# GpSimd makes the LayerNorm shift; first LayerNorm of the second stage in place; four state buffers for the scans; other slots

**Trace summary.** One profiled execution on the slowest core, in us unless ns is written; L12 is line 12 of the kernel. 1 busy time (PEld: TensorE's weight loads), 2 busy tenths in 40 slices (PEclk: granted clock), 3 DMA queues, 4 the chain that ended last, 5 costly groups with the idle time before them and its releaser, 6 DMA issues. The chain is left out here.

```text
span 3002.6 us, 38407 instructions
## 1 busy us (share of the span) xinstructions
PE 2711.7 (90%) x13060; PEld 2073.9 (69%) x13060; DVE 2403.5 (80%) x2643; ACT 1534.0 (51%) x2392; POOL 1843.4 (61%) x984
## 2 busy tenths in 40 slices
PE   5899999999997976999999999999999999999978
PEld 4677787777776654676676776766766767667666
DVE  6888888888887179788788797887887978878892
ACT  3122212212221466757767667577576675775861
POOL 3333233333333078778788787887787877877890
PEclk8899999999999988999999999999999999999989
DMA  3000000000000111111021021010210210101100
GB/s 125 8 28 15 14 14 28 14 14 28 14 15 7 42 64 64 47 31 57 22 79 57 22 79 50 29 58 22 78 58 22 78 50 29 64 20 65 57 15 14
DMA packets 58240, 120.12 MB, mean 40 GB/s; under 512 B 8018, under 2 KB 35668, under 8 KB 58068
## 3 DMA queue, kind: packets, MB, share of 16 engines
q1 hardware_dynamic: 57268, 116.85, 11.2%
q10 hardware_dynamic: 800, 1.08, 0.1%
HBM read 100.62 MB, written 17.30 MB: 39 GB/s over the span
## 5 line engine op out<-in xcount | busy, mean ns | idle before, releaser
L1457 POOL TENSOR_TENSOR drive<-b_all,du 128x1024 f32<-128x1024 f32 x512 | 1236.7, 2430 | 292.2 <-DVE state L1698 281.2
L1698 DVE TENSOR_TENSOR_SCAN state<-pd,drive 128x1024 f32<-128x1024 f32 x512 | 1157.5, 2279 | 242.9 <-ACT pd L1248 99.3
L1248 ACT ACTIVATE pd<-delta,a_neg 128x511 f32<-128x511 f32 x1024 | 659.2, 681 | 254.3 <-DVE state L1698 254.1
L789 PE MATMUL py<-ident,state 128*128 128x128 f32 x4096 | 537.4, 282 | 116.4 <-DVE state L1698 87.5
L789 PEld LDWEIGHTS py<-ident,state 128*128 128x128 f32 x4096 | 481.6, 146 | 226.4 <-DVE state L1698 106.6
L1416 POOL TENSOR_TENSOR prod<-prod 128x512 f32<-128x512 f32 x128 | 236.1, 1869 | 477.9 <-DVE prod L1615 477.9
L956 PE MATMUL pm<-xh,w_dt 128*128 128x512 f32 x512 | 232.8, 599 | 26.7 <-ACT xh L1281 26.7
L1207 ACT COPY quarters_in<-pc 128x512 f32<-128x512 f32 x64 | 37.5, 585 | 411.7 <-PE pc L658 411.7
L926 PE MATMUL pm<-m_hidden,tap_diag 128*128 128x512 f32 x512 | 227.7, 592 | 0.0
L956 PEld LDWEIGHTS pm<-xh,w_dt 128*128 128x128 f32 x512 | 95.3, 191 | 129.5 <-issue 127.1
L1073 PE MATMUL pm<-wd,m_hidden 128*128 128x256 f32 x768 | 179.2, 393 | 1.1 <-DVE m_hidden L1742 1.1
(11 more groups left out here) (165 smaller groups left out, 4840.0 us busy)
## 6 DMA issues: line engine op xcount, KB each, us to landing
b_all<-b_mid SPq DMA_DIRECT2D x128, 512.0 KB, 6.0
x_in<-in_L_attn_a_x SPq DMA_DIRECT2D x16, 512.0 KB, 4.0
x_mid<-x_res SPq DMA_DIRECT2D x16, 512.0 KB, 2.9
x_front<-x_mid SPq DMA_DIRECT2D x16, 512.0 KB, 4.5
x_back<-x_mid SPq DMA_DIRECT2D x16, 512.0 KB, 4.2
out_x<-x_back SPq DMA_DIRECT2D x16, 512.0 KB, 3.2
tap_diag<-in_L_attn_a_filter_time ACTq DMA_DIRECT2D x1, 1024.0 KB, 6.7
hidden<-in_L_attn_b_W_in SPq DMA_DIRECT2D x1, 1024.0 KB, 4.8
```

What stands on the lines that cost most here:

```text
L789: mm = nc.tensor.matmul(ps_y[:, t * P:(t + 1) * P], state[u % STATES][:, j, t * P:(t + 1) * P], ident[:], start=(g == 0 and j == 0 and t = ...
L1248: e = nc.scalar.activation(decay[u % 2][:, j, 1:], delta[:, k, 1:], ACT.Exp, scale=a_neg[:, k, n:n + 1])
L1457: nc.gpsimd.tensor_tensor(drive[u % DRIVES][:], b_all[:, g * GN:(g + 1) * GN, :], du[:, k, :].unsqueeze(1).to_broadcast([P, GN, L]), ALU.m ...
L1698: nc.vector.tensor_tensor_scan(state[u % STATES][:].rearrange("p g n -> p (g n)"), decay[u % 2][:].rearrange("p g n -> p (g n)"), drive[u ...
```

**Old kernel.**

| what | value |
|---|---|
| time, median of 3 runs | 3003.37 us (3002.7 to 3005.11) |
| profiled execution | 3004.35 us, its span 3002.6 us |
| mean granted TensorE clock | 0.962 of full speed |
| TensorE busy | 2711.7 us, 90% of the span |
| VectorE busy | 2403.5 us, 80% |
| GpSimd busy | 1843.4 us, 61% |
| ScalarE busy | 1534.0 us, 51% |
| drive (L1457, GpSimd) | 512 of 2430 ns mean |
| scan (L1698, VectorE) | 512 of 2279 ns mean |

**Reference program.**

```
x: 16 x 512 x 256, f32
x = x + hyena(layernorm(x))        # two long convolutions through FFTs       } first stage
x = x + ffn(layernorm(x))          # silu(gate) * up, down; 768 hidden        }
x = x + mamba(layernorm(x))        # see below                                } second stage
x = x + ffn(layernorm(x))          # the same weights                         }

def layernorm(x): return (x - mean) / sqrt(var + 1e-5)

def mamba(x):
    xh, z = split(x @ W_in + b_in)                 # 512 channels each
    xh = silu(causal_conv(xh, 4 taps) + conv_b)
    Bmat = xh @ W_x[:, 16:] + b_x[16:]             # 16 states
    delta = softplus(xh @ W_dt + b_dt)
    h[t] = exp(delta[t] * A) * h[t-1] + delta[t] * xh[t] * Bmat[t]   # 512 channels x 16 states
    y = h.sum(states) + xh * D
    return (y * silu(z)) @ W_out + b_out
```

**Modification.** There are three parts. The shift (minus mean times reciprocal deviation) of all LayerNorms in both stages is now made by GpSimd right behind its power, and the factor -0.5 gives the mean its sign; VectorE loses its shift and the wait before it. `x_front` is gone: the rows are loaded to `x_norm` and normalized in place, so the load is issued after the rows of B have been stored and the second LayerNorm's transpose of an earlier block is done; for block 1 the load moves from slot 18 of the front to behind `keep_b(0, 0)`. The states get four buffers. The slot tables of the second stage and of the front, the order of PSUM banks and the waits that go with it are new; the tables of the first stage are unchanged.

```diff
-STATES = 3
+STATES = 4
 POOL1_AT = dict(scale0=-28, combine=(7, 36), residual=(39, 39, 42, 47), scale1=53)
...
-FRONT_SP = dict(load=5, second=18, rows=95)
+FRONT_SP = dict(load=7, second=18, rows=95)
...
-POOL_AT = dict(scale0=-29, fix=(-5, -3, 0, 7), du=(-2, -2, 9, 14), scale1=47, gate_y=(21, 28, 32, 40))
-DVE_AT = dict(moment0=-32, shift0=-30, pads=-25, delta=(-6, -3, 1, 10), skip=(11, 21, 30, 38), residual=(39, 40, 41, 43), moment1=44,
-              shift1=45, hidden=(61, 61, 62, 62, 63, 63), residual4=(66, 68, 69, 69), lost=(-9, -6, -2, 3), split=(-26, 49))
+POOL_AT = dict(scale0=-26, fix=(-6, -3, 2, 7), du=(-2, -1, 11, 18), scale1=45, gate_y=(16, 24, 33, 40))
+DVE_AT = dict(moment0=-32, shift0=-28, pads=-24, delta=(-6, -3, 1, 8), skip=(13, 21, 30, 38), residual=(39, 40, 40, 43), moment1=43,
+              shift1=48, hidden=(61, 61, 62, 62, 63, 63), residual4=(66, 66, 68, 69), lost=(-9, -5, -2, 3), split=(-26, 50))
...
-            nc.vector.tensor_scalar(moments[:, :, 0:1], merged[:, :, 0:1], 0.5, None, ALU.mult).then_inc(done, 1)
+            nc.vector.tensor_scalar(moments[:, :, 0:1], merged[:, :, 0:1], -0.5, None, ALU.mult).then_inc(done, 1)
...
-        def row_scale(moments):
-
-            return nc.gpsimd.tensor_tensor(moments[:, :, 2:3], moments[:, :, 1:2], neg_half[:].unsqueeze(2), ALU.pow)
+        def scale_and_shift(pool, moments, shift, scaled, shifted, count):
+
+            nc.gpsimd.tensor_tensor(moments[:, :, 2:3], moments[:, :, 1:2], neg_half[:].unsqueeze(2), ALU.pow).then_inc(scaled, 1)
+            pool.wait_ge(scaled, count + 1)
+            nc.gpsimd.tensor_tensor(shift, moments[:, :, 0:1], moments[:, :, 2:3], ALU.mult).then_inc(shifted, 1)
...
-            x_front = sb("x_front", [P, TT, D], F32, work)
...
-            in_bank = (1, 2, 0, 1, 0, 1, 2, 1)
-            conv_bank = (2, 0, 1, 1)
+            in_bank = (2, 0, 1, 2, 1, 2, 0, 2)
+            conv_bank = (0, 1, 2, 2)
...
-                    if enters and not (isinstance(b, int) and b == B - 2):
-                        sp.wait_ge(ln_normed[0], (b + 2) * TT)
-                        sp.dma_start(x_front[:], src[b + 2]).then_inc(xf_loaded, 16)
                     if settles:
                         sp.wait_ge(out_stored[p], half * 16)
                         sp.dma_start(x_back[p][:], src[b]).then_inc(xb_loaded[p], 16)
                     if enters:
                         keep_b(b + 1, 1 - p)
+                        if not at(b, B - 2):
+                            if not at(b, 0):
+                                sp.wait_ge(ln_turned[1], (b + 2) * KD - 2 * KD)
+                            sp.dma_start(x_norm[:], src[b + 2]).then_inc(xf_loaded, 16)
                         for g in range(NG):
                             sp.wait_ge(drive_ready, b * UNITS + UNITS - NG + g + 1)
                             spread_b(1 - p, g)
...
-                    if s == FRONT_SP["second"]:
-                        sp.wait_ge(ln_normed[0], TT)
-                        sp.dma_start(x_front[:], src[1]).then_inc(xf_loaded, 16)
                     if s == FRONT_SP["rows"]:
                         keep_b(0, 0)
+                        sp.dma_start(x_norm[:], src[1]).then_inc(xf_loaded, 16)
                         for g in range(NG):
                             spread_b(0, g)
...
-                def ln_shift(b, w):
-                    dve.wait_ge(ln_rstd[w], b + 1)
-                    nc.vector.scalar_tensor_tensor(shift[:, w], moments[:, w, :, 0:1], -1.0, moments[:, w, :, 2:3],
-                                                   ALU.mult, ALU.mult).then_inc(ln_shifted[w], 1)
```

More of the change, by code:

```diff
@@ L55 @@
                spec1=(29, 32), out=(16, 38), gate0=(23, 25), gate1=(46, 47), hidden=(57, 58, 61, 62, 67, 68), residual4=(83, 96))
[L56 to L63, removed]
@@ L76 @@
-POOL_AT = dict(scale0=-29, fix=(-5, -3, 0, 7), du=(-2, -2, 9, 14), scale1=47, gate_y=(21, 28, 32, 40))
-DVE_AT = dict(moment0=-32, shift0=-30, pads=-25, delta=(-6, -3, 1, 10), skip=(11, 21, 30, 38), residual=(39, 40, 41, 43), moment1=44,
-              shift1=45, hidden=(61, 61, 62, 62, 63, 63), residual4=(66, 68, 69, 69), lost=(-9, -6, -2, 3), split=(-26, 49))
+SETUP_PE = dict(filt=(-47, -25), ffn=(5, 7, 10, 12, 16, 16, 16, 18, 19, 20, 20))
+SETUP_ACT = dict(odd=(-44, -21), repeat=(-17, 19), wp=(-40, -37), ffn=(7, 8, 9, 10, 12, 13, 14, 17, 17, 20, 21), w_in=24)
@@ new lines @@
+SETUP_POOL = dict(taps=23)
+SETUP_DVE = dict(fold=(-35, -19), join=(-23, -10), wp=(-32, -32), scale=(2, 3, 14), ffn=(7, 8, 8, 9, 16, 16, 17, 18), w_in=37)
+LAST_AT = (0, 0, 0, 0, 0, 0, 0, 0, 0, 0, 3, 10, 15, 17, 19, 20, 20, 20, 22, 27, 30, 31, 31, 36, 37, 40, 44, 47, 48, 52, 52, 52,
+           54, 54, 56, 56, 57, 57, 57, 57, 58, 59, 60, 63, 67, 68, 70, 72, 74, 79, 80, 81, 82, 83, 85, 86, 87, 88, 89, 89, 90, 91,
+           92, 93, 94, 94, 94, 94, 94, 94, 94, 94, 94, 94, 94, 94, 94, 94, 94, 94, 94, 94, 94, 94, 94, 94, 94, 94, 94, 94, 94, 94,
+           94, 94, 94, 94)
@@ new lines @@
+FRONT_SP = dict(load=7, second=18, rows=95)
+FRONT_PE = dict(turn0=18, in_=(19, 27, 35, 38, 38, 43, 43, 43), conv=(43, 48, 49, 53), step=(56, 79, 82, 88), b=79)
+FRONT_ACT = dict(apply0=14, turned0=14, put_in=(22, 27, 35, 36, 37, 41, 44, 44), put_conv=(44, 44, 44, 47), silu=55, pre=(57, 74, 79),
+                 b=78, exp=(57, 78, 79), onep=(64, 78, 80), log=(78, 79, 80))
+FRONT_POOL = dict(scale0=47, fix=(71, 72), du=(76, 76))
+FRONT_DVE = dict(moment0=1, shift0=1, pads=18, split0=11, lost=(75, 76, 78), delta=(78, 82))
@@ new lines @@
+PE_AT = dict(turn0=-28, in_=(-26, -25, -25, -24, -23, -23, -23, -22), conv=(-21, -21, -19, -17), step=(-14, -11, -7, -2), b=-9,
+             z=(10, 20, 28, 36), out=(38, 38, 38, 41), turn1=47, gate=(49, 50, 55, 55, 56, 56), up=(57, 59, 59, 60, 62, 62),
+             down=(63, 63, 64, 65))
+ACT_AT = dict(apply0=-26, turned0=-26, put_in=(-23, -22, -22, -22, -21, -21, -19, -19), put_conv=(-16, -16, -15, -12), silu=-12,
+              pre=(-9, -8, -2, 1), b=-5, exp=(-9, -6, -2, 2), log=(-7, -4, -1, 4), copy=(9, 19, 26, 33), apply1=46, turned1=50,
+              gate=(53, 53, 58, 58, 60, 60), silu_g=61, onep=(-9, -5, -1, 4))
@@ L246, in build @@
         with work:
-            x_front = sb("x_front", [P, TT, D], F32, work)
+            x_norm = sb("m_norm", [P, TT, D], F32, work)
             x_back = [sb(f"x_back{p}", [P, TT, D], F32, work) for p in range(2)]
-            x_norm = sb("m_norm", [P, TT, D], F32, work)
             xt_parts = [sb(f"m_xt_{part}", [P, KD, L], F32R, work) for part in ("hi", "lo")]
@@ L329, in pipeline @@
                 sweep(B + 1, 1, B // 2, (2,))
-            down_bank = (0, 1, 2, 0)
-            out_bank = (1, 2, 0, 2)
-            in_bank = (1, 2, 0, 1, 0, 1, 2, 1)
-            conv_bank = (2, 0, 1, 1)
[L335 to L340, removed]
+            down_bank = (1, 2, 0, 1)
+            out_bank = (2, 0, 1, 0)
+            in_bank = (2, 0, 1, 2, 1, 2, 0, 2)
+            conv_bank = (0, 1, 2, 2)
+            gate_bank = (0, 1, 2, 0, 2, 0)
+            step_bank = (2, 1, 2, 0)
+            up_bank = (1, 0, 1, 2, 1, 2)
+            z_bank = (1, 0, 0, 2)
+            turn_bank = ((0, 1), (0, 1))
+            b_bank = 1
             def pipeline_a(eng, part_a, setup_a, front):
@@ L475, in front @@
                             sp.wait_ge(x_stored[q], 16)
-                        sp.dma_start(x_front[:], src[0]).then_inc(xf_loaded, 16)
+                        sp.dma_start(x_norm[:], src[0]).then_inc(xf_loaded, 16)
                         for q in range(2):
                             sp.dma_start(x_back[q][:], src[q]).then_inc(xb_loaded[q], 16)
-                    if s == FRONT_SP["second"]:
-                        sp.wait_ge(ln_normed[0], TT)
-                        sp.dma_start(x_front[:], src[1]).then_inc(xf_loaded, 16)
                     if s == FRONT_SP["rows"]:
                         keep_b(0, 0)
+                        sp.dma_start(x_norm[:], src[1]).then_inc(xf_loaded, 16)
                         for g in range(NG):
@@ L805, in turn_y @@
                     elif k == 2:
-                        if at(b, 15):
-                            pe.wait_ge(gate_put, 89)
+                        if at(b, 0):
+                            pe.wait_ge(y_skipped, 2)
                         else:
-                            pe.wait_ge(abs_put, (b + 1) * KI + 3)
+                            pe.wait_ge(hid_ready, (b - 1) * KH + 2)
                     elif k == 3:
                         if at(b, 0):
-                            pe.wait_ge(y_skipped, 3)
+                            pe.wait_ge(abs_put, 7)
                         else:
@@ L948, in steps @@
                             pe.wait_ge(conv_put, 1)
-                        elif at(b, 1):
-                            pe.wait_ge(y_skipped, 2)
                         else:
-                            pe.wait_ge(hid_ready, (b - 2) * KH + 4)
+                            pe.wait_ge(y_skipped, (b - 1) * KI + 3)
```

(32 more changed lines are left out.)

**Predicted.** TensorE was taken to set the pace in both stages. From 3003.4 us, 16 for the blocks and 2 for the first stage came off and 3 at the junction went on: 2988 us, range 2970 to 3004.

**After the run.** The kernel now needs 1.7% less time.

The kernel after the change takes 2953.16 us (median of 4 runs, 2950.44 to 2953.85) against 3003.28 us: a ratio of 0.983, 95% interval 0.9813 to 0.9847. It is 50 us faster, where 2988 us had been predicted and 2970 us was the low end of the range.

The account below looks back on a forecast made before the run.

Parts of the forecast that it names:

- What bounds the kernel: TensorE, with 25 to 28 us idle per 400.: Both stages: TensorE sets the pace, busy 375.2 us of 400 in the second and 372.2 in the first.
- The change leaves TensorE's matmuls as they are, so it can only win from their idle time.: Both stages: matmuls stay, so gain comes only from the 25 to 28 us per 400 in which TensorE idles.
- Fourth buffer and shift together return 1.0 us per block, 16 us in all; the shift, 1.2 us each at two per block, is only a side gain.: Second-stage blocks: fourth buffer and VectorE's lost shift save 1.0 us of TensorE's time per block, 16 us in all.
- The fourth state buffer is the part of the change that reaches TensorE's waits for scans.: Second-stage scans: a fourth buffer removes most of their 26.4 us of waits for a free state, 2.6 us per block.
- VectorE's waits for the decays stay, and hold the return down.: VectorE, second stage: 70.5 us of waits for decays over about ten blocks stay, keeping the return to 1.0 us per block.
- The first stage gives 2 us.: First stage: with its slots unchanged, it gains 2 us.
- Block 1's load ahead of the first spread of B costs 3 us at the junction.: Junction of the stages: block 1's rows load ahead of the first spread of B, costing up to 4.5 us, say 3.
- The rows loaded in place are in time in the steady part.: Steady part: the load starts some four units, 15 us, before its moments are due, and costs nothing.

**Why the kernel became faster than predicted.**

The main cause is a single small instruction. In the kernel before, one of VectorE's two LayerNorm shifts per block, 128x4 numbers with both inputs in SBUF, began while GpSimd was multiplying a drive and was held until that drive ended: 2.23 us instead of 0.14. The scan behind it came late, TensorE stood idle 2.7 us, and the 3 us of matmuls after that were granted a clock of 0.50. Moving the shift to GpSimd with nothing else changed took the kernel to 0.9902 of its time, 29 of the 50 us; adding to that kernel a spare instruction of the same form at the old place, used by nobody, took it back to 0.9997; writing the shift as four instructions of one tensor each, still on VectorE, gave 0.9927. With the shift alone put back on VectorE in the kernel after the change, 21 us were lost again. With the shift on GpSimd, or written as those four instructions, the granted clock never fell in eight blocks; with the shift or the spare instruction held up on VectorE it fell in every block, or in four of eight where the shift was put back into the kernel after the change.

- *What bounds the kernel: TensorE, with 25 to 28 us idle per 400.* Right; after the change it is busy 383 to 388 us of 400 in the second stage.
- *The change leaves TensorE's matmuls as they are, so it can only win from their idle time.* This step does not hold. With the shift moved alone, eight blocks lost 7.9 us of idle time and 9.6 us of busy time, for the same matmuls: they no longer ran behind a gap at the lower clock. The mean granted clock of 0.99 hid this; in the three stretches around the gap it was 1.00, 0.92 and 0.50. For the whole change the step is nearly true in size (23.7 us of idle time and 2.9 us of busy time in eight blocks), but by luck: other matmuls became slower, the transposes of the normalized rows for one, which go from 16.6 to 22.3 us.
- *Fourth buffer and shift together return 1.0 us per block, 16 us in all; the shift, 1.2 us each at two per block, is only a side gain.* This is the step that failed by most, and it is the term that put the sum wrong. The mean of 1185 ns is that of two kinds, 0.14 and 2.23 us, and the long one stood right in front of a scan that TensorE was waiting for. The shift alone returned 2.2 us per block (119.48 to 117.29), and all parts together 3.3 (to 116.15); the term should have been about 50 us. Nor did GpSimd take over as much as VectorE lost: it makes the shift in 0.20 us.
- *The fourth state buffer is the part of the change that reaches TensorE's waits for scans.* This was put first and is a smaller part: taken out of the full change it costs 9 us (0.983 to 0.986). Of TensorE's waits for scans in eight blocks (28.6 us before) the shift moved alone left 22.1, the full change with three buffers 9.1, and the fourth buffer 6.4. Most of their fall came from the slots and the rows in place, to which the prediction gave nothing.
- *VectorE's waits for the decays stay, and hold the return down.* They stay (56.5 us in eight blocks before, 85.7 after), but they held nothing down: the block became 3.3 us shorter while they grew.
- *The first stage gives 2 us.* No run shows that. TensorE is busy as much in its steady stretch, and its own shifts were never held up before (0.147 to 0.165 us, all 32). Its last LayerNorm comes 1.8 us earlier after the change (975.7 against 977.5 us), 3.1 us later with the shift moved alone, and 2.7 us earlier again in the kernel with three buffers, whose first stage is that of the kernel after.
- *Block 1's load ahead of the first spread of B costs 3 us at the junction.* The runs do not bear this out. From the copy of the rows of B to the first scan it takes 11.3 us after the change instead of 8.9 (1045.5 to 1056.8, and 1052.9 to 1061.8), but it takes 11.3 us too with the new slots alone, where that load is not ahead of the spread (1047.4 to 1058.7). So the longer way belongs to the slots. They more than make up for it, as the copy comes earlier: by 5.5 us with the slots alone, by 7.4 after the whole change.
- *The rows loaded in place are in time in the steady part.* Right: no instruction that waits for the load shows among VectorE's waits of the eight blocks after.

The parts do not add up from single runs, and the order counts. Starting with the shift: it gives 29 us, slots and in-place rows on top of it 13 (0.9902 to 0.986), and the fourth buffer 9 (to 0.983). Starting with the slots: they give 4.5 us, fourth buffer and in-place rows together 26 (0.9985 to 0.9899), and the shift 21. So the shift is worth 21 to 29 us, the largest single part that was measured, and about half of the gain; the 95% interval of each ratio is 3 to 5 us to either side. What the rows in place do by themselves was not run; they free the 4 KB per partition that the fourth buffer takes.

The Trainium skill, "SBUF — State Buffer", section "Who interferes with whom", says that a VectorE instruction with two inputs in SBUF contends with a GpSimd instruction that reads SBUF; the section "Summary: rules for kernel authors" of the same page says that the second of them to issue is blocked until the first finishes. The traces agree: the shift ends within 0.03 us of the end of the drive in the kernel before and in the one with the spare instruction, and the scan, whose decays lie in PSUM, keeps its 2.28 us beside any drive.

**What to carry to other kernels.**

When a tiny instruction has a mean far above its shortest time, look at its minimum and maximum and at what GpSimd runs at that moment: here an instruction with two SBUF inputs on VectorE, begun beside a GpSimd multiply, cost the rest of that multiply. Give such an instruction to GpSimd itself, or write it with one tensor and a scalar per partition. And price a gap of TensorE with the slower matmuls behind it: with the shift moved alone they gave back 9.6 us in eight blocks, and the idle time 7.9. A mean clock of 0.99 over a long window can hide them; read the clock in short windows around the gap.

**What the runs showed of the hardware.**

The one-column form with a scalar per partition is not held up by a drive: 64 of them, 0.186 to 0.206 us each, where the two-tensor form of 128x4 took up to 2.23 us at the same slot.

Behind TensorE's gap of 2.7 us the granted clock was 0.50. With the shift moved alone, where the waits at that place are at most 0.9 us, it stayed at 1.00. It did not take a gap of 2.7 us, though: with the new slots alone no wait is longer than 1.7 us, and the clock fell all the same in every one of the eight blocks, behind a wait of 1.1 us and one of 1.7 us that follow each other closely.

The kernel after still has instructions with two SBUF tensors whose longest time is far above their shortest: those that merge the moments and, with more time in all, one of the softplus (minimum, median, maximum in ns over eight blocks):

```profile
L118 DVE TENSOR_TENSOR m_merged<-m_stats x16: 167/188/1372, 1512.2 to 2366.2; 128x4 f32<-128x4 f32 x16
L119 DVE SCALAR_TENSOR_TENSOR m_merged<-m_stats x16: 153/158/2397, 1512.4 to 2366.3; 128x4 f32<-128x4 f32 x16
L120 DVE TENSOR_TENSOR m_merged<-m_stats x16: 153/163/2332, 1512.5 to 2366.4; 128x4 f32<-128x4 f32 x16
L122 DVE SCALAR_TENSOR_TENSOR m_merged<-m_merged x16: 167/170/2284, 1514.8 to 2366.6; 128x4 f32<-128x4 f32 x16
L1711 DVE SCALAR_TENSOR_TENSOR delta<-delta,expo x33: 666/1591/2844, 1484.0 to 2413.2; 128x512 f32<-128x512 f32 x33
```

That this is the same stall is inferred from their form; what it costs there was not tried.
